# A routed-expert kernel whose pair loops are written out, with one semaphore per expert group

## Chip, cores and metric

The kernel runs on one core of a Trainium2 chip. The metric is the device time of one execution in microseconds (us).

## The reference

A block of 1024 tokens with 256 features passes three stages, each added to its input:

```python
x = x + 0.5 * ffn(layernorm(x))       # router, 32 experts, 4 of them per token, and a shared expert
x = x + attn(layernorm(x))            # time mix and channel mix, with their own layer norms
x = x + 0.5 * ffn(layernorm(x))       # the same feed-forward weights again
```

```python
def ffn(flat):
    scores = sqrt(softplus(flat @ router_w.T))
    idx = top_k(scores + expert_bias, 4)
    probs = scores at idx, divided by their sum
    for e in range(32):
        g, u = clip(flat @ gate_w[e].T, -7, 7), clip(flat @ up_w[e].T, -7, 7)
        out += probs[:, e] * ((silu(g) * u) @ down_w[e].T)
    return out + the same for a shared expert, without probs
```

Everything is float32; the experts' inner width is 128.

## The kernel before

Tokens are computed only by the experts that they chose. `mixture(f)` runs once for each of the two feed-forward stages (f = 0 and 1), and each engine has its own part of it. The 4096 chosen slots (1024 tokens times 4) are sorted by expert and cut into 32 tiles of 128 slots. A "pair" is one tile with one expert that has slots in it; there are at most 32 + 31 = 63 pairs (`NPAIR`). Which expert and which tile pair j has is known only at run time, and stands in two small tables, `e_tab` and `t_tab`.

Ahead of the pairs lie the layer norm, the router's logits (L465), the choice of four experts, the rank of each slot (L484 to L493), and an "inversion": one-hot matmuls (L503) that turn "slot of a token" into "token of a slot". Between the eight token tiles of the inversion TensorE runs filler matmuls (`warm`, L444). The result `x_row` releases GpSimd, which gathers the token rows of each tile by an indirect DMA (L385) into a ring of four buffers. In the first stage the layer-normed tokens are turned for TensorE in two groups of four tiles (L452), ScalarE copies them from PSUM (L738), and the logits of a group follow.

A pair j takes these steps on the engines:

- TensorE turns the gated hidden tile of pair j (L551), turns the gathered rows of tile j + 4 as long as there are tiles left (L526), runs the gate-up matmuls of pair j + 2 (L542), and the down projection of pair j (L556). Weights are picked by an expert number in a register.
- ScalarE copies the turned hidden tile (L802), keeps the turned tile j + 4 (L788), copies the tile that pair j + 3 needs (L798), by a tile number in a register, and applies silu to the gate of pair j + 2 (L806).
- VectorE clips the gate-up result of pair j + 2 (L1126), adds the down projection of pair j to its tile's rows (L1146), and gates the hidden tile of pair j + 2 (L1132).

Pairs 0 to 28 or so, in which a tile is still turned, are called turning pairs here, the others plain pairs. On each engine the pairs stand as four written-out pairs, then rounds of eight in a loop with a run-time counter (`Fori`), then a tail of three. At the head of each round one instruction loads the round's numbers into registers: twelve on TensorE (L534) and VectorE (L1136), eight on ScalarE (L791). Waits compare a semaphore with a register that is computed from the counter.

SyncE issues all direct DMAs from one queue in the order of its program. The experts' weights come in four groups of eight experts, 3 MB each, on one semaphore:

```python
            experts(0)
            store_rows(0)
            experts(1)

            sp.wait_ge(experts_in, 2 * GROUP_DONE)
            experts(2)

            sp.wait_ge(experts_in, 3 * GROUP_DONE)
            experts(3, 1)
```

The second argument of `experts` makes its four pieces wait for that pair's add, and two pairs more for each piece. TensorE waits for groups 0 and 1 ahead of the first pair, and for a further group at the head of each turning round.

Of the kernel before, what the change touches and what calls it, by code (L numbers as in the profile page):

```python
# [34 lines left out]
UNROLL = 8  # L35
GROUP, PIECE = 8, 2
GROUP_DONE = 16 * 2 * (GROUP // PIECE)
PEELED = 4
TURN_ROUNDS = (ST - 4 - PEELED) // UNROLL
ROUNDS = (NPAIR - 3 - PEELED) // UNROLL  # L40

assert UNROLL == GROUP and PEELED + 2 + UNROLL <= 2 * GROUP and GROUP * (TURN_ROUNDS + 1) == E
assert TURN_ROUNDS * UNROLL == ST - 4 - PEELED and ROUNDS * UNROLL == NPAIR - 3 - PEELED
# [9 lines left out]
TURN_BANKS = ((0, 2), (0, 6, 6))  # L53
# [25 lines left out]
def macaron_block(nc, x, router, bias, wgu, wd, vecs, wsq, wkey, wval, out):  # L79
# [8 lines left out]
    with ExitStack() as ctx:  # L88
# [26 lines left out]
        upper_e = sb("upper_e", [E, E])  # L115
# [9 lines left out]
        ones_f = sb("ones_f", [E, P])  # L125
# [111 lines left out]
        shared_in, experts_in, attn_in = sem("shared_in"), sem("experts_in"), sem("attn_in")  # L237
# [4 lines left out]
        rows_turned, turned_copied = sem("rows_turned"), sem("turned_copied")  # L242
# [30 lines left out]
        def _(sp):  # L273
# [7 lines left out]
            def experts(group, first_pair=None):  # L281

                for n in range(0, GROUP, PIECE):
                    if first_pair is not None:
                        sp.wait_ge(y_added, first_pair + n)
                    these = slice(GROUP * group + n, GROUP * group + n + PIECE)
                    sp.dma_start(w_gu[:, these], wgu[:, these]).then_inc(experts_in, 16)
                    sp.dma_start(w_d[:, these], wd[:, these]).then_inc(experts_in, 16)
# [149 lines left out]
        def _(pe):  # L438
# [7 lines left out]
            def turn_tokens(f, group):  # L446

                lo, hi = NORM_GROUPS[f][group]
# [6 lines left out]
            def logits(f, group):  # L455

                lo, hi = NORM_GROUPS[f][group]
                pe.wait_ge(turned_copied, KD * (FIRST_NORM[f] + group + 1))
# [20 lines left out]
            def mixture(f):  # L479
# [17 lines left out]
                def invert(part, done):  # L497
                    for t in range(NT):
# [7 lines left out]
                        if part == 0 and t < NT - 1:  # L506
                            warm(6, 5)
# [3 lines left out]
                warm(8, 5)  # L511
# [26 lines left out]
                def gate_up(j, u, e):  # L538

                    due = pe.lower_val(j + (base + 1))  # L540
# [12 lines left out]
                def down(j, u, e):  # L553

                    due = pe.lower_val(j + (base + 1))
                    pe.matmul(bank[5 + u][:, 0:D], hidT[:, u, :], w_d[:, bass.ds(e, 1), :], start=True, stop=True) \  # L556
                        .wait_op(hidT_copied, due, "sem-ge").then_inc(y_done, 1)
# [19 lines left out]
                if f == 0:  # L577

                    pe.wait_ge(experts_in, 2 * GROUP_DONE)
# [3 lines left out]
                e = experts_of(0, 4)  # L583
                warm(16)
                turn_x(0, 0, nth(0))
                gate_up(0, 0, e[2])
# [3 lines left out]
                gate_up(1, 1, e[3])  # L590
# [10 lines left out]
                e = experts_of(last - 2, 8)  # L601
                turn_hid(last - 2, last % 2)
                gate_up(last, last % 2, e[4])
                down(last - 2, last % 2, e[2])
                for j in range(last - 1, NPAIR):
# [3 lines left out]
                    down(j, j % 2, e[j - last + 4])  # L609
# [120 lines left out]
        def _(act):  # L730
            def copy_turned(n, lo, hi, b0, scale=None, shift=None):

                for k in range(KD):
# [9 lines left out]
            def copy_tokens(f, group):  # L743
                copy_turned(FIRST_NORM[f] + group, *NORM_GROUPS[f][group], TURN_BANKS[f][group])
# [23 lines left out]
            def mixture(f):  # L768
# [25 lines left out]

                def copy_x(kept, u, t):

                    act.wait_ge(xsT_kept, kept)
                    nc.scalar.copy(xsT[:, u:u + 1], xsT_all[:, bass.ds(t, 1)]).then_inc(xsT_copied, 1)  # L798
# [9 lines left out]
                def pairs(at, count, keep):  # L808

                    t = tiles_of(at + 4, count)  # L810
                    for v in range(count):
                        copy_hid(at + v, v % 2)
                        if keep:
                            keep_x(at + (v + 4), v % 2)
                        copy_x(at + (f * ST + v + 4) if keep else ST * (f + 1), (v + 1) % 2, t[v])
# [563 lines left out]
```

## Time and profile before

| | |
|---|---|
| time, median of 3 runs | 452.57 us (450.47 to 453.05) |
| the profiled execution | 450.1 us, span 448.3 us, mean granted TensorE clock 0.943 |
| busy share of the span | TensorE 83%, its weight loads 65%, VectorE 63%, ScalarE 46%, GpSimd 40% |
| chain that ended last, by engine | TensorE 66%, VectorE 13%, DMA 7%, issue 5%, ScalarE 4%, GpSimd 3% |
| its largest lines | L542 24%, L556 12%, L657 6%, L664 6% |
| instruction queues | q8: 12 packets, 0.20 MB; q14: 12 packets, 0.10 MB; 0.2% of 16 engines each |

In the profile PE is TensorE's matmuls, PEld its weight loads (they overlap the matmuls), DVE is VectorE, ACT ScalarE, POOL GpSimd and SP SyncE; a q behind an engine's name is its sequencer. The chain of waits is followed back from the last instruction, at each step to what released it. "issue" is time in which an engine waited for nothing that the profile shows. PEclk is the granted TensorE clock as a share of 2.4 GHz.

### The profile page before, as it was taken

The numbers are of one execution on the slowest core, as the hardware profiler recorded it, in microseconds if no ns is written. First come the engines' busy times: TensorE is split into PE (matmuls) and PEld (weight loads), VectorE is DVE, ScalarE is ACT, GpSimd is POOL, SyncE is SP. The second block draws the span as 40 slices with busy tenths as digits, with TensorE's granted clock in tenths as the row PEclk, the third lists the DMA queues.
The fourth block names the chain that finished last, engine by engine and source line by source line (L and its number), as shares of the span: only waits on it lengthen the run. The fifth ranks groups of instructions, "written<-read, shape, count | busy, mean of one in ns | idle before, by whom it ended". The sixth has DMA issues, their size and how long they took to land.

```text
span 448.3 us, 7597 instructions
## 1 busy us (share of the span) xinstructions
PE 372.7 (83%) x2132; PEld 289.8 (65%) x2133; DVE 283.2 (63%) x765; ACT 207.5 (46%) x605; POOL 179.3 (40%) x204
## 2 busy tenths in 40 slices
PE   5986999999999229796999999879799999999800
PEld 5674788877777226454478557749588888777600
DVE  5375667677777688986036304548366677777757
ACT  1652666555554105719413544245366665555231
POOL 5008855306666253830011000103875522657634
PEclk9999999999999859998999999979899999999955
DMA  7975774612222660000000100000322210222295
GB/s 250 405 273 215 230 266 150 203 45 82 82 82 94 195 213 5 0 1 0 0 1 0 47 1 0 33 16 19 86 86 72 80 37 24 94 82 83 94 295 174
DMA packets 25560, 46.11 MB, mean 103 GB/s; under 512 B 3648, under 2 KB 16064, under 8 KB 25536
## 3 DMA queue, kind: packets, MB, share of 16 engines
q1 hardware_dynamic: 19392, 29.03, 19.2%
q0 software_dynamic: 6144, 16.79, 11.3%
q8 instruction: 12, 0.20, 0.2%
q14 instruction: 12, 0.10, 0.1%
HBM read 34.27 MB, written 11.53 MB: 102 GB/s over the span
## 4 chain that ended last, share of the span: by engine, by line
PE 66%; DVE 13%; DMA 7%; issue 5%; ACT 4%; POOL 3%; SPq 1%; ACTq 0%; DVEq 0%; POOLq 0%
PE bank L542 24%; PE bank L556 12%; PE bank L657 6%; PE bank L664 6%; DVE x_tok L1197 4%; PE bank L636 4%; PE bank L551 4%; DMA arena<-n_rows,x_row 3%; PE bank L444 3%; PE bank L526 3%; DMA arena<-y_rows 3%; DVE bn L976 2%; PE bank L465 1%; POOL arena L385 1%; DVE arena L1221 1%
## 5 line engine op out<-in xcount | busy, mean ns | idle before, releaser
L542 PE MATMUL bank<-w_gu,arena 128*128 x504 | 132.1, 385 | 3.1 <-ACT arena L798 2.0
L542 PEld LDWEIGHTS bank<-w_gu,arena 128*128 128x128 f32 x504 | 86.4, 191 | 14.8 <-ACT arena L798 3.3
L385 POOL DMA_INDIRECT arena<-n_rows,x_row x64 | 64.6, 1009 | 77.5 <-DVE x_row L1097 44.9
L399 POOL DMA_INDIRECT y_rows<-arena,y_row x64 | 62.7, 980 | 62.3 <-DVE arena L1146 59.6
L1146 DVE SCALAR_TENSOR_TENSOR arena<-arena,again,bank 128x256 f32 x126 | 60.6, 481 | 27.2 <-PE bank L556 26.2
L1126 DVE TENSOR_SCALAR arena<-bank 128x256 f32<-128x256 f32 x126 | 53.5, 425 | 37.3 <-PE bank L542 35.1
L556 PE MATMUL bank<-w_d,arena 128*128 x252 | 75.5, 381 | 0.7 <-ACT arena L802 0.7
L806 ACT ACTIVATE arena<-arena 128x128 f32<-128x128 f32 x126 | 39.0, 310 | 76.6 <-DVE arena L1126 76.6
L375 POOL TENSOR_TENSOR rstd<-var_eps,neg_half 128x4 f32<-128x4 f32 (+1 forms) x11 | 11.6, 1063 | 104.1 <-DVE var_eps L989 91.3
L556 PEld LDWEIGHTS bank<-w_d,arena 128*128 128x128 f32 x252 | 47.2, 190 | 8.8 <-ACT arena L802 2.5
L798 ACT COPY arena<-arena 128x256 f32 x124 | 50.6, 408 | 0.0
L444 PE MATMUL bank<-upper,ones 128*128 128x128 bf16 x450 | 33.7, 238 | 20.1 <-DVE var_eps L1215 15.4
L1132 DVE SCALAR_TENSOR_TENSOR arena<-arena,owned 128x128 f32<-128x128 f32 x126 | 44.3, 351 | 6.7 <-ACT arena L806 6.2
L444 PEld LDWEIGHTS bank<-upper,ones 128*128 128x128 bf16 x450 | 30.5, 109 | 20.9 <-DVE var_eps L1215 15.8
L551 PE MATMUL bank<-ident,arena 128*128 128x128 f32 x126 | 35.3, 280 | 9.2 <-issue 9.2
L802 ACT COPY arena<-bank 128x128 f32<-128x128 f32 x126 | 31.6, 251 | 12.4 <-PE bank L551 12.4
L1197 DVE SCALAR_TENSOR_TENSOR x_tok<-arena,prob,x_tok 128x256 f32<-128x256 f32 x48 | 26.9, 596 | 9.1 <-DMA arena<-y_rows 8.5
L551 PEld LDWEIGHTS bank<-ident,arena 128*128 128x128 f32 x126 | 17.8, 141 | 19.5 <-issue 13.3
L526 PE MATMUL bank<-ident,arena 128*128 128x128 f32 x128 | 25.0, 280 | 4.6 <-DMA arena<-n_rows,x_row 4.6
L664 PE MATMUL bank<-w_val,arena 128*128 128x256 f32 x128 | 28.1, 379 | 0.0
L657 PE MATMUL bank<-arena,w_key 128*128 128x512 f32 x64 | 27.8, 592 | 0.0
L788 ACT COPY arena<-bank 128x256 f32 (+1 forms) x64 | 23.8, 374 | 7.6 <-PE bank L526 7.6
(158 smaller groups left out, 454.2 us busy)
## 6 DMA issues: line engine op xcount, KB each, us to landing
w_gu<-in_wgu SPq DMA_DIRECT2D x16, 512.0 KB
arena<-y_rows SPq DMA_DIRECT2D x16, 512.0 KB, 6.0
w_d<-in_wd SPq DMA_DIRECT2D x16, 256.0 KB
n_rows<-n_tok SPq DMA_DIRECT2D x4, 512.0 KB, 5.8
w_sq<-in_wsq SPq DMA_DIRECT2D x5, 256.0 KB, 2.7
x_tok<-in_x SPq DMA_DIRECT2D x2, 512.0 KB, 4.2
arena<-n_rows,x_row POOLq DMA_INDIRECT x64, 2.8
w_key<-in_wkey SPq DMA_DIRECT2D x2, 512.0 KB, 3.7
```

What stands on the lines that cost most here:

```text
L385: nc.gpsimd.indirect_dma_start(out=xs[:, s % XRING, :], out_offset=None, in_=n_dram, in_offset=bass.IndirectOffsetOnAxis(ap=x_row[:, s:s + ...
L399: nc.gpsimd.indirect_dma_start(out=y_dram, out_offset=bass.IndirectOffsetOnAxis(ap=y_row[:, s:s + 1], axis=0), in_=y_all[:, s, :], in_offs ...
L444: pe.matmul(bank[b][:, 0:P], ones[:], upper[:], start=True, stop=True)
L542: mm = pe.matmul(bank[2 + u][:, 0:2 * I], xsT[:, u, k, :], w_gu[:, bass.ds(e, 1), k, :], start=(k == 0), stop=(k == KD - 1))
L551: pe.transpose(bank[4][:, 0:P], hid[:, u, :], ident[:]).then_inc(hid_turned, 1)
L556: pe.matmul(bank[5 + u][:, 0:D], hidT[:, u, :], w_d[:, bass.ds(e, 1), :], start=True, stop=True) \
L657: mm = pe.matmul(bank[KEY_BANKS[n % 4]][:], w_key[:, k, b * P:(b + 1) * P], xc[:, 1, k, :], start=(k == 0), stop=(k == KD - 1))
L664: mm = pe.matmul(bank[b0 + t // 2][:, t % 2 * D:(t % 2 + 1) * D], kkT[:, c, t * P:(t + 1) * P], w_val[:, c, :], start=(c == 0), stop=(c == ...
L798: nc.scalar.copy(xsT[:, u:u + 1], xsT_all[:, bass.ds(t, 1)]).then_inc(xsT_copied, 1)
L1126: nc.vector.tensor_scalar(guc[:, u, :], bank[2 + u][:, 0:2 * I], -ALPHA, ALPHA, ALU.max, ALU.min).then_inc(clipped, 1)
L1146: nc.vector.scalar_tensor_tensor(out=y_t, in0=y_t, scalar=again[:, bass.ds(j, 1)], in1=bank[5 + u][:, 0:D], op0=ALU.mult, op1=ALU.add).the ...
L1197: ins = nc.vector.scalar_tensor_tensor(out=x_tok[:, t, :], in0=outputs, scalar=prob[:, t, k:k + 1], in1=x_tok[:, t, :], op0=ALU.mult, op1= ...
```

## The change

- The run-time loops over pairs become straight code for all 63 pairs on TensorE, ScalarE and VectorE. Semaphore waits compare with constants.
- Expert and tile numbers are loaded one at a time (`CHUNK = 1`), just ahead of their first use, instead of eight or twelve at the head of a round.
- A tile is turned three pairs ahead of its pair (`LEAD = 3`) instead of four, on TensorE and ScalarE. ScalarE's copy for pair j + 3 then waits for the keep-copy of the same tile just ahead of it.
- Each expert group has its own semaphore. SyncE issues group 2 without a wait, and group 3 from the add of pair 8 on instead of pair 1; the attention weights follow eight pairs later than before. TensorE waits for group g at pair 8g.
- Between the inversion's tiles two fillers stand instead of six, behind it two instead of eight, and the eight between the first token groups go.
- In the first stage tokens are turned in four groups of two tiles, the first group's logits go ahead of the third group's turn, and VectorE takes two of the eight copies from PSUM.
- Five small tables of the counting matmuls become float16.

```diff
-UNROLL = 8
 GROUP, PIECE = 8, 2
-PEELED = 4
+GROUPS = E // GROUP
+CHUNK = 1
+LEAD = 3
...
+TURN_GROUPS = (((0, 2), (2, 4), (4, 6), (6, 8)), NORM_GROUPS[1])
+TURN_BANKS = ((0, 2, 5, 0), (0, 6, 6))
+DVE_TURNS = (2, 3)
...
-        upper_e = sb("upper_e", [E, E])
+        upper_e = sb("upper_e", [E, E], F16)
-        ones_f = sb("ones_f", [E, P])
+        ones_f = sb("ones_f", [E, P], F16)
-        cnt_rep = sb("cnt_rep", [E, P])
+        cnt_rep = sb("cnt_rep", [E, P], F16)
-        begun = sb("begun", [E, NPAIR + 1])
+        begun = sb("begun", [E, NPAIR + 1], F16)
...
# SyncE
             experts(1)
-
-            sp.wait_ge(experts_in, 2 * GROUP_DONE)
             experts(2)
-
-            sp.wait_ge(experts_in, 3 * GROUP_DONE)
-            experts(3, 1)
+            experts(3, GROUP)
...
-                sp.wait_ge(y_added, GROUP + 2 * n + 1)
+                sp.wait_ge(y_added, 2 * GROUP + 2 * n + 1)
...
# TensorE
-                            warm(6, 5)
+                            warm(2, 5)
...
-                warm(8, 5)
+                warm(2, 5)
...
+                    if f == 0 and j % GROUP == 0 and j < E:
+                        pe.wait_ge(experts_in[j // GROUP], GROUP_DONE)
...
-                            mm.wait_op(xsT_copied, due, "sem-ge")
+                            mm.wait_op(xsT_copied, j + base + 1, "sem-ge")
...
-                def pairs(at, count, turn):
-
-                    e = experts_of(at, count + 4)
-                    for v in range(count):
-                        turn_hid(at + v, v % 2)
-                        if turn is not None:
-                            turn_x(v, v % XRING, turn + 16 * (v // XRING))
-                        gate_up(at + (v + 2), v % 2, e[4 + v])
-                        down(at + v, v % 2, e[2 + v])
+                def pairs(count):
+
+                    for j in range(count):
+                        turn_hid(j, j % 2)
+                        if j + LEAD < ST:
+                            turn_x(j + LEAD, (j + LEAD) % XRING, nth(j + LEAD))
+                        gate_up(j + 2, j % 2, expert_of(j + 2))
+                        down(j, j % 2, recent[j])
...
-                pe.wait_ge(xsT_kept, f * ST + 2)
-                turn_x(3, 3, nth(3))
-                pairs(0, PEELED, nth(4))
-                with pe.Fori(0, TURN_ROUNDS) as i:
-
-                    pe.wait_ge(experts_in, i * GROUP_DONE + 2 * GROUP_DONE)
-                    pairs(i * UNROLL + PEELED, UNROLL, i * (16 * UNROLL // XRING) + nth(4 + PEELED))
-                with pe.Fori(TURN_ROUNDS, ROUNDS) as i:
-                    pairs(i * UNROLL + PEELED, UNROLL, None)
+                pairs(NPAIR - 3)
...
             turn_tokens(0, 0)
-            warm(8)
             turn_tokens(0, 1)
             pe.wait_ge(router_in, 32)
-            for half in range(2):
-                logits(0, half)
+            logits(0, 0)
+            turn_tokens(0, 2)
+            turn_tokens(0, 3)
+            for group in range(1, 4):
+                logits(0, group)
...
# ScalarE
+                def pairs(count):
+
+                    for j in range(count):
+                        copy_hid(j, j % 2)
+                        if j + LEAD < ST:
+                            keep_x(j + LEAD, (j + LEAD) % 2)
+                        copy_x(f * ST + min(j + 4, ST), (j + 1) % 2, j + 3)
+                        silu(j + 2, j % 2)
...
                 keep_x(0, 0)
                 keep_x(1, 1)
+                keep_x(2, 0)
                 for j in range(2):
-                    keep_x(2 + j, j)
-                    copy_x(f * ST + j + 2, 1 - j, t[2 + j])
+                    copy_x(f * ST + j + 2, 1 - j, j + 1)
                     silu(j, j)
...
# VectorE
-                pairs(0, PEELED, f == 0)
-                with dve.Fori(0, ROUNDS) as i:
-                    pairs(i * UNROLL + PEELED, UNROLL)
+                for j in range(NPAIR - 3):
+                    clip(j + 2, j % 2)
+                    add_y(j, j % 2, f == 0 and j == 0)
+                    gate(j + 2, j % 2)
```

`expert(j)` and `tile(j)` are new: each loads the number of pair j into a register when the program first asks for it, and `recent` keeps the last three experts for the down projections.

## Rows read from the trace of the kernel before

**Rows 1.** Chain of waits, turning pairs; columns: start us, us, what

```profile
62.23 0.87 PE bank L542 x4
...
63.86 0.86 PE bank L542 x4
...
65.15 0.59 issue
...
66.30 0.87 PE bank L542 x4
```

**Rows 2.** Chain of waits, plain pairs

```profile
114.72 0.87 PE bank L542 x4
...
116.13 0.86 PE bank L542 x4
...
117.43 0.83 issue
...
118.58 0.98 PE bank L542 x4
```

**Rows 3.** Line L534, whole execution, then 310 to 312 us

```profile
L534 PEldq TENSOR_LOAD <-e_tab x20: 342/852/1074, 34.7 to 417.6; - x20
...
L534 PEldq TENSOR_LOAD <-e_tab x1: 342/342/342, 310.9 to 310.9; - x1
```

**Rows 4.** Line L551; ns min/median/max, first to last start us, forms

```profile
L551 PE MATMUL bank<-ident,arena x63: 272/273/325, 43.9 to 145.4; 128*128 128x128 f32 x63
...
L551 PE MATMUL bank<-ident,arena x63: 272/273/417, 319.9 to 421.4; 128*128 128x128 f32 x63
```

**Rows 5.** Timeline, a plain pair; start us, us, instruction [idle before <-releaser]

```profile
114.84 0.48 DVE L1146 SCALAR_TENSOR_TENSOR arena<-arena,again,bank 128x256 f32 x1 [0.20 <-PE bank L556]
...
115.24 0.35 DVE L1132 SCALAR_TENSOR_TENSOR arena<-arena,owned 128x128 f32<-128x128 f32 x1
...
115.64 0.14 PEld L551 LDWEIGHTS bank<-ident,arena 128*128 128x128 f32 x1
...
115.86 0.73 PEld L542 LDWEIGHTS bank<-w_gu,arena 128*128 128x128 f32 x4
```

**Rows 6.** Timeline, VectorE's add of a turning pair

```profile
64.12 0.48 DVE L1146 SCALAR_TENSOR_TENSOR arena<-arena,again,bank 128x256 f32 x1 [0.56 <-PE bank L556]
```

**Rows 7.** Timeline, a turning pair, ScalarE's copy and TensorE's weight loads

```profile
62.63 0.41 ACT L798 COPY arena<-arena 128x256 f32 x1
...
63.59 0.73 PEld L542 LDWEIGHTS bank<-w_gu,arena 128*128 128x128 f32 x4
```

**Rows 8.** Chain of waits ahead of the loops

```profile
12.55 3.51 PE bank L465 x32
...
31.16 0.13 PE bank L503 x4
31.28 0.34 PE bank L444 x6
...
33.79 5.55 DMA arena<-n_rows,x_row
...
313.19 3.51 DMA arena<-n_rows,x_row
```

**Rows 9.** Waits of SyncE's DMA queue; us in total, times, longest

```profile
SPq L287 <- DMA w_d<-in_wd: 9.5, 1, 9.5
```

**Rows 10.** Windows; us, busy us (x instructions) by engine, PEclk, DMA share, GB/s

```profile
14.00:26.00 12.00, 11.41 (x64) 6.78 (x64) 6.77 (x36) 6.58 (x12) 0.00 (x0) 1.00 1.04 398
26.00:28.00 2.00, 2.00 (x39) 1.99 (x36) 1.83 (x14) 0.00 (x0) 0.00 (x0) 1.00 0.16 60
220.00:240.00 20.00, 20.00 (x80) 14.24 (x79) 6.75 (x15) 3.91 (x7) 3.34 (x2) 1.00 0.00 1
300.00:303.00 3.00, 3.00 (x22) 2.29 (x21) 1.67 (x12) 0.00 (x0) 0.00 (x0) 0.50 0.00 0
```

**Rows 11.** Timeline, ScalarE's products of the inversion

```profile
28.51 2.45 ACT L780 ACTIVATE arena<-arena,token_no 128x128 f16<-128x128 f16 x8 [2.90 <-DVE arena L1085]
```

More of the change, by code:

```diff
@@ L236, in macaron_block @@
         router_in, vec_in = sem("router_in"), sem("vec_in")
-        shared_in, experts_in, attn_in = sem("shared_in"), sem("experts_in"), sem("attn_in")
+        shared_in, attn_in = sem("shared_in"), sem("attn_in")
+        experts_in = [sem(f"experts_in{group}") for group in range(GROUPS)]
         pool_const, pool_step = sem("pool_const"), sem("pool_step")
@@ L446, in turn_tokens @@
             def turn_tokens(f, group):
-                lo, hi = NORM_GROUPS[f][group]
+                lo, hi = TURN_GROUPS[f][group]
                 pe.wait_ge(rows_normed, NT * f + hi)
@@ L608, in mixture @@
                         shared_down(f, 0)
-                    down(j, j % 2, e[j - last + 4])
+                    down(j, j % 2, recent[j])
                 for b in range(1, 4):
@@ L743, in copy_tokens @@
             def copy_tokens(f, group):
-                copy_turned(FIRST_NORM[f] + group, *NORM_GROUPS[f][group], TURN_BANKS[f][group])
+                copy_turned(FIRST_TURN[f] + group, *TURN_GROUPS[f][group], TURN_BANKS[f][group],
+                            parts=(0,) if f == 0 and group in DVE_TURNS else range(KD))
             def exps(f, group):
@@ L793, in tiles_of, with tile @@
                         skip_runtime_bounds_check_because="a tile's number is a count of at most ST - 1 boundaries")[1]
+                numbers = {}
+                def tile(j):
+                    if j not in numbers:
+                        first = j // CHUNK * CHUNK
+                        values = tiles_of(first + 1, min(CHUNK, NPAIR - first))
+                        numbers.clear()
+                        numbers.update({first + n: value for n, value in enumerate(values)})
+                    return numbers[j]
                 def copy_x(kept, u, t):
                     act.wait_ge(xsT_kept, kept)
-                    nc.scalar.copy(xsT[:, u:u + 1], xsT_all[:, bass.ds(t, 1)]).then_inc(xsT_copied, 1)
+                    nc.scalar.copy(xsT[:, u:u + 1], xsT_all[:, bass.ds(tile(t), 1)]).then_inc(xsT_copied, 1)
                 def copy_hid(j, u):
@@ L806, in silu @@
                     nc.scalar.activation(sg[:, u, :], guc[:, u, 0:I], ACT.Silu).then_inc(silu_done, 1)
[L808 to L815, printed above, removed]
-                        silu(at + (v + 2), v % 2)
+                def pairs(count):
[5 more added lines that the diff above has]
+                        silu(j + 2, j % 2)
                 act.wait_ge(sh_h_ready, 2 * (f + 1))
                 act.wait_ge(pairs_ready, f + 1)
-                t = tiles_of(0, 4)
                 act.wait_ge(xs_turned, f * ST + 1)
@@ L906, in key_silu @@
                     nc.scalar.activation(kkT[:, b, :], bank[KEY_BANKS[n % 4]][:], ACT.Silu).then_inc(kk_silu, 1)
-            for group in range(2):
+            for group in range(4):
                 copy_tokens(0, group)
@@ L1138, in tiles_of, with tile, add_y @@
                         skip_runtime_bounds_check_because="a tile's number is a count of at most ST - 1 boundaries")[1]
-                def add_y(j, u, t, first=False):
-                    y_t = y_all[:, bass.ds(t, 1), :].rearrange("p a d -> p (a d)")
+                numbers = {}
+                def tile(j):
+                    if j not in numbers:
+                        first = j // CHUNK * CHUNK
+                        values = tiles_of(first + 1, min(CHUNK, NPAIR - first))
+                        numbers.clear()
+                        numbers.update({first + n: value for n, value in enumerate(values)})
+                    return numbers[j]
+                def add_y(j, u, first=False):
+                    y_t = y_all[:, bass.ds(tile(j), 1), :].rearrange("p a d -> p (a d)")
                     if not first:
@@ L1151, in mixture @@
                     gate(j, j)
-                def pairs(at, count, first=False):
-                    t = tiles_of(at, count + 4)
-                    for v in range(count):
-                        clip(at + (v + 2), v % 2)
-                        add_y(at + v, v % 2, t[1 + v], first and v == 0)
-                        gate(at + (v + 2), v % 2)
-                pairs(0, PEELED, f == 0)
-                with dve.Fori(0, ROUNDS) as i:
-                    pairs(i * UNROLL + PEELED, UNROLL)
+                for j in range(NPAIR - 3):
+                    clip(j + 2, j % 2)
+                    add_y(j, j % 2, f == 0 and j == 0)
+                    gate(j + 2, j % 2)
                 last = NPAIR - 1
-                t = tiles_of(last - 2, 4)
                 clip(last, last % 2)
-                add_y(last - 2, last % 2, t[1])
+                add_y(last - 2, last % 2)
                 gate(last, last % 2)
-                add_y(last - 1, (last - 1) % 2, t[2])
-                add_y(last, last % 2, t[3])
+                add_y(last - 1, (last - 1) % 2)
+                add_y(last, last % 2)
                 dve.wait_ge(scores_chosen, NT * (f + 1))
```

74 lines of the change are left out of this document (42 added, 32 removed).

## The prediction

> **What bounds the kernel now.** I read the page first (its rows stand in the table above), then the chain of waits in the two expert loops, then the windows and the transfers ahead of each loop. The page gives TensorE 66% of the chain, and its two largest lines are the loop's matmuls, L542 and L556. The chain of a turning pair shows TensorE alone: gate-up matmuls start at 62.23 and again at 63.86, a pair each 1.63 us, with no wait between [rows 1]. A plain pair (no tile left to turn) takes 116.13 - 114.72 = 1.41 us in the same way [rows 2]. Both are the sum of TensorE's own matmuls, so inside a round TensorE is full. Between rounds it isn't: 63.86 to 66.30 is 2.44 us, 116.13 to 118.58 is 2.45 us, each with a piece "issue" in it, 0.59 and 0.83 us, in which TensorE has no instruction [rows 1, 2]. That is the round's end: a branch, then a load of twelve expert numbers on TensorE's sequencer, median 852 ns [rows 3].
>
> From the first to the last pair a mixture takes 145.4 - 43.9 = 101.5 us, and the second one 421.4 - 319.9 = 101.5 us [rows 4]. Ahead of each loop lies a chain of small steps that ends in the first gather of token rows; I come to it in B.
>
> **A. The loops written out.** Branches and batch loads go. At full pace 62 intervals, 29 turning and 33 plain, take 29 x 1.63 + 33 x 1.41 = 93.8 us [rows 1, 2]. So 7.7 us of each mixture are breaks and the slow first pair, 15.4 us in both. In their place each pair loads one number on TensorE (two pairs ahead of its down projection), one on ScalarE and one on VectorE.
>
> Price of a single load: four numbers took 342 ns, twelve 852 ns, so 64 ns a number on a base of 86 ns, and one costs about 0.15 us; with the hand-over to the next instruction I take 0.21 us. On TensorE it stands behind the hidden transpose, which waits for VectorE's gate, and in front of the gate-up weights. In a plain pair the gate ends at 115.24 + 0.35 = 115.59, the transpose's weights go out at 115.64, and the gate-up weights are due at 115.86 [rows 5]. Of these 0.22 us some part is today's address arithmetic; I put the free cover at half, 0.11 us. So 0.10 us of the load sticks out at first. A stall also delays the next transpose against its gate, which gives the same amount of cover back, so about half stays: 0.05 us x 33 x 2 = 3.3 us. Ends: nothing, if the arithmetic shrinks with the register waits gone; the whole 0.21 us on 66 plain pairs, 13.9 us.
>
> In a turning pair two more transposes stand ahead and the same load is covered. VectorE's load falls between its clip and the wait for the down projection (the clip ends, then 0.20 us idle [rows 5]), and I price it at nothing.
>
> By the Trainium skill (Runtime: NRT & Kernel Launch, "Instruction fetch mechanics") a register load costs about 200 ns a register even in bulk; this trace shows 64 ns a number behind the base. By the page's figure the load with its hand-over would be 0.26 us instead of 0.21, the stall 0.075 us a pair, and the sum 1.7 us worse. The trace's figure is used.
>
> Straight code also has to be fetched. VectorE hiccups once where new code arrives: its add waits 0.56 us at 64.12 instead of 0.20 [rows 5, 6]. I take three of these 0.36 us among the plain pairs of a mixture, 2.0 us in both; ends 0 and 4.
>
> Lead three instead of four: the number of transposes is the same, but ScalarE's copy of the tile now follows its own keep-copy of that very tile. Today's copy is done at 62.63 + 0.41 = 63.04 and needed at 63.59 [rows 7]; the added wait costs it some 0.2 us of these 0.55. Behind it stands only the activation, which waits for VectorE's clip. Nothing in the sum; if that cover were gone, the excess would be paid on 58 turning pairs. A term: 15.4 - 3.3 - 2.0 = 10.1 us.
>
> **B. Start of the first mixture.** The first gather starts at 33.79 and lands after 5.55 us; the same gather of the second mixture takes 3.51 us [rows 8]. The difference is expert group 2: SyncE waited 9.5 us for groups 0 and 1 [rows 9]; the stream ran at 398 GB/s up to 26 us and at 60 GB/s up to 28 [rows 10], and only then came group 2, with the gather behind it. Without the wait group 2 follows group 1 directly: 3.1 MB at 398 GB/s is 7.9 us, from about 26.5 to about 34.5 (an estimate). Group 3 moves to pairs 8 to 14, away from the first gathers; it is due at pair 22, eight pairs of 1.63 us behind its last piece.
>
> The gather itself starts earlier. Turning the first tokens in four groups lets a quarter of the logits (3.51 us in all [rows 8]) run while VectorE still normalises, and eight fillers go: 1.0 us, ends 0 and 1.4. In the inversion a tile takes 0.13 us of matmuls and 0.34 us of six fillers [rows 8]; with two fillers 0.24 us, which over eight tiles would give 1.8 us, but ScalarE's products end at 28.51 + 2.45 = 30.96 [rows 11], so 1.2 us remain. The half-precision count matmuls lie on this path too; I take nothing for them. The gather is issued at 33.79 - 2.2 = 31.6, and lands a good microsecond behind group 2, at about 35.7 instead of 39.3. B: 3.5 us; ends 2.0 (earlier issue, same delay) and 4.5.
>
> **C. Start of the second mixture.** No transfers there. The inversion's fillers are TensorE-bound, 1.8 us of saving, and the first pair no longer stands behind a fourth turned tile; I take 2.2 us, ends 1.0 and 4.0.
>
> Sum: 10.1 + 3.5 + 2.2 = 15.8 us off the profiled execution's 450.1, so 434.3. The median of the runs shown is 452.57, 2.5 us above that execution; for a median I forecast **436** (436.8, rounded down because one run, 450.47, lies at the profiled execution's level). Its own range: 428.5 (no stall, no hiccup, upper ends of B and C: 8.1 better) to 442 (twice the stall, lower ends of B and C: 6 worse).
>
> **Rivals.**
> - *The load is paid in full.* Each plain pair 0.21 us longer: 436 + 10.6 = 447. For it: the gate-up weights have at most 0.22 us [rows 5]. Against: the period then stretches, which gives cover back. 0.15.
> - *The clock falls.* Fewer fillers leave TensorE emptier just before the loops. From 300 to 303 us the granted clock was 0.50, which is 1.2 GHz, after TensorE had been waiting for the router's choice [rows 10]. The first mixture doesn't show such a fall ahead of its loop today. A fall in its first pairs doubles some 3 us of matmuls: 436 + 3 = 439. The Trainium skill (TensorE: Matmul & The Clock Gate, "HAM oscillation") says that idle gaps put TensorE back to half rate, which the second mixture's start agrees with. 0.12.
> - *ScalarE's copy becomes the bound of turning pairs.* It decides once the new wait costs more than 0.55 us; at 0.65 us it is 0.1 x 58 = 6 us: 442. 0.07.
> - *Slower: code fetch.* If each fetched block stopped TensorE and VectorE as long as a packet of the instruction queue takes (0.2% of 16 engines over 448 us in 12 packets, about 1.2 us), some 20 new blocks (an estimate, below the 24 packets of today's two instruction queues) would cost 24 us in place of the 5.3 us of stalls and hiccups: 436 - 5.3 + 24 = 455. It decides from 1.1 us a block. Against: from 220 to 240 us TensorE runs straight code at 20.00 of 20.00 us busy [rows 10]. 0.07.
> - *No net change.* VectorE's load isn't hidden and its chain (add, gate, transpose: 114.84 to 115.64 [rows 5]) sets the plain pair; at 0.24 us more on 66 pairs, 16 us, the gain is gone: 452. 0.04.
>
> **Numbers.** The forecast's own case has 0.55. Range 428 to 448: it takes in the forecast, the paid load, the clock and ScalarE's copy, 0.89 together, less what of them falls beyond the ends. A measurement of this kernel tells about 0.5% (2.3 us) from no change. Faster by more: 0.89. Within: 0.04. Slower: 0.07.
>
> **What would show it.** Right: the intervals of L551 have no 2.4 us steps, turning pairs stay 1.63, plain ones lie at 1.41 to 1.50, the first L526 of mixture one is near 36 us, and SyncE has no wait on the experts' DMA. Wrong: plain pairs of 1.6 us with idle "issue" ahead of L542's weight loads (load paid); 0.50 clock in 36 to 45 us; idle ahead of L542 released by ScalarE's copy in turning pairs; gaps at regular counts of instructions, with instruction packets beside them. A total above 448 with none of these would mean that the breaks were never the bound.

## The result and the profile after

The changed kernel takes 439.84 us (median; 439.27 to 440.20), the kernel before, on the same chip, 451.52 (450.25 to 453.05). The ratio is 0.9739, 95% interval 0.9699 to 0.9778: faster by 2.6%. The runs further down were taken on several chips: each ratio is to the kernel before on the same chip, and runs of different chips are set against each other by their ratios. The forecast was 436 with a range of 428 to 448. The profiled executions stand at 439.27 and 450.1 us, so 10.8 us went where 15.8 were forecast.

The page of the changed kernel; the gate-up matmuls are L545 now (L542 before), the hidden transpose L554 (L551), the expert number's load L536 (L534), ScalarE's copy L819 (L798) and its keep-copy L798 (L788), VectorE's gate L1146 (L1132). In the edited kernels further down the lines move by a few, as the gate to L1148:

```profile
span 437.5 us, 7121 instructions
...
q8 instruction: 18, 0.29, 0.3%
q14 instruction: 19, 0.16, 0.1%
...
L545 PE MATMUL bank<-w_gu,arena 128*128 x504 | 136.2, 393 | 3.8 <-ACT arena L819 2.2
L545 PEld LDWEIGHTS bank<-w_gu,arena 128*128 128x128 f32 x504 | 85.6, 189 | 25.7 <-issue 11.7
...
L819 ACT COPY arena<-arena 128x256 f32 x124 | 50.2, 405 | 28.6 <-ACT arena L798 26.1
```

Two rows ask for attention: 25.7 us of idle time ahead of the gate-up weights, with "issue" as the largest part, and 26.1 us in which ScalarE's copy waits for its own keep-copy. Only one of them turns out to cost time.

Where the 10.8 us come from is read from the first and last hidden transpose of each mixture, as in [rows 4]; the third row is the 34 transposes of the first mixture's plain pairs:

```profile
L554 PE MATMUL bank<-ident,arena x63: 272/273/331, 41.8 to 141.5; 128*128 128x128 f32 x63
...
L554 PE MATMUL bank<-ident,arena x63: 272/273/331, 311.3 to 410.3; 128*128 128x128 f32 x63
...
L554 PE MATMUL bank<-ident,arena x34: 272/273/331, 90.4 to 141.5; 128*128 128x128 f32 x34
```

| | before | after | gain | forecast |
|---|---|---|---|---|
| A, both loops, first to last pair | 101.6 + 101.5 | 99.7 + 99.0 | 4.4 | 10.1 |
| B, start to the first pair | 43.86 | 41.78 | 2.1 | 3.5 |
| C, last pair of one mixture to the first of the next | 174.43 | 169.78 | 4.65 | 2.2 |
| behind the last pair | 26.97 | 27.26 | -0.3 | 0 |

So A is short by 5.7 us, B by 1.4, and C gives 2.45 more. The row of the plain pairs says where A is short: 33 intervals in 51.05 us are 1.547 us for a plain pair, not the 1.41 of [rows 2] and not the 1.46 that the forecast's stall would give. The turning pairs stand at 1.63, as in [rows 1]:

```profile
60.92 0.87 PE bank L545 x4
...
62.55 0.87 PE bank L545 x4
...
64.18 0.87 PE bank L545 x4
```

No 2.4 us steps at the ends of rounds are left. But each plain pair now looks like this in the timeline:

```profile
110.03 0.35 DVE L1146 SCALAR_TENSOR_TENSOR arena<-arena,owned 128x128 f32<-128x128 f32 x1
...
110.56 0.14 PEld L554 LDWEIGHTS bank<-ident,arena 128*128 128x128 f32 x1
...
110.88 0.73 PEld L545 LDWEIGHTS bank<-w_gu,arena 128*128 128x128 f32 x4 [0.18 <-issue]
```

The expert number's load of this pair, and under it all of the execution's (ns min/median/max, first and last start):

```profile
L536 PEldq TENSOR_LOAD <-e_tab x1: 298/298/298, 110.4 to 110.4; - x1
...
L536 PEldq TENSOR_LOAD <-e_tab x126: 295/304/538, 37.0 to 406.8; - x126
```

The gate ends at 110.38, the load starts at 110.4 and takes 298 ns, and the gate-up weights go out at 110.88: 0.50 us behind the gate, where it was 115.86 - 115.59 = 0.27 us in [rows 5]. The 126 loads have a median of 304 ns.

### The profile page after: what moved, and what is told of

The parts are those of the page before. It is cut to its first block, busy times and chain, and to the rows that moved or that the text cites. A ratio compares the mean times of both kernels' runs of the same rounds, so it can differ in the third digit from the quotient of the medians.

```text
span 437.5 us, 7121 instructions
## 1 busy us (share of the span) xinstructions
PE 370.5 (85%) x2048; PEld 283.7 (65%) x2048; DVE 284.2 (65%) x766; ACT 215.2 (49%) x606; POOL 178.3 (41%) x204
## 4 chain that ended last, share of the span: by engine, by line
PE 67%; DVE 13%; DMA 8%; ACT 6%; issue 3%; POOL 2%; SPq 1%; ACTq 0%; DVEq 0%; POOLq 0%
PE bank L545 27%; PE bank L558 12%; PE bank L664 6%; PE bank L671 6%; DVE x_tok L1214 5%; DMA arena<-n_rows,x_row 4%; PE bank L528 3%; PE bank L643 3%; PE bank L554 3%; DMA arena<-y_rows 3%; PE bank L441 2%; DVE arena L1238 2%; PE bank L467 2%; DVE bn L990 1%; DMA y_rows<-arena,y_row 1%
## 5 line engine op out<-in xcount | busy, mean ns | idle before, releaser
L545 PE MATMUL bank<-w_gu,arena 128*128 x504 | 136.2, 393 | 3.8 <-ACT arena L819 2.2
L545 PEld LDWEIGHTS bank<-w_gu,arena 128*128 128x128 f32 x504 | 85.6, 189 | 25.7 <-issue 11.7
L1171 DVE SCALAR_TENSOR_TENSOR arena<-arena,again,bank 128x256 f32 x126 | 60.5, 480 | 26.1 <-PE bank L558 26.0
L1140 DVE TENSOR_SCALAR arena<-bank 128x256 f32<-128x256 f32 x126 | 53.5, 424 | 35.7 <-PE bank L545 34.1
L819 ACT COPY arena<-arena 128x256 f32 x124 | 50.2, 405 | 28.6 <-ACT arena L798 26.1
L1146 DVE SCALAR_TENSOR_TENSOR arena<-arena,owned 128x128 f32<-128x128 f32 x126 | 44.3, 352 | 3.9 <-ACT arena L827 3.9
L441 PE MATMUL bank<-upper,ones 128*128 128x128 bf16 x374 | 28.9, 239 | 20.1 <-DVE var_eps L1232 15.4
L441 PEld LDWEIGHTS bank<-upper,ones 128*128 128x128 bf16 x374 | 25.5, 109 | 21.1 <-DVE var_eps L1232 15.8
L554 PE MATMUL bank<-ident,arena 128*128 128x128 f32 x126 | 34.5, 274 | 0.0
L671 PE MATMUL bank<-w_val,arena 128*128 128x256 f32 x128 | 28.1, 379 | 0.0
L671 PEld LDWEIGHTS bank<-w_val,arena 128*128 128x128 f32 x128 | 24.3, 190 | 3.6 <-issue 0.5
L528 PE MATMUL bank<-ident,arena 128*128 128x128 f32 x128 | 24.5, 274 | 1.8 <-DMA arena<-n_rows,x_row 1.7
L798 ACT COPY arena<-bank 128x256 f32<-128x256 f32 x64 | 23.9, 375 | 2.7 <-PE bank L528 2.6
```

The costliest lines, as they stand in the source:

```text
L441: pe.matmul(bank[b][:, 0:P], ones[:], upper[:], start=True, stop=True)
L554: pe.transpose(bank[4][:, 0:P], hid[:, u, :], ident[:]).then_inc(hid_turned, 1)
L671: mm = pe.matmul(bank[b0 + t // 2][:, t % 2 * D:(t % 2 + 1) * D], kkT[:, c, t * P:(t + 1) * P], w_val[:, c, :], start=(c == 0), stop=(c == ...
L819: nc.scalar.copy(xsT[:, u:u + 1], xsT_all[:, bass.ds(tile(t), 1)]).then_inc(xsT_copied, 1)
L1140: nc.vector.tensor_scalar(guc[:, u, :], bank[2 + u][:, 0:2 * I], -ALPHA, ALPHA, ALU.max, ALU.min).then_inc(clipped, 1)
L1171: nc.vector.scalar_tensor_tensor(out=y_t, in0=y_t, scalar=again[:, bass.ds(j, 1)], in1=bank[5 + u][:, 0:D], op0=ALU.mult, op1=ALU.add).the ...
```

## Theory and rivals

Theory A: the load of a single number takes twice what the forecast put in, and it lies on a loop that spans two pairs: gate of pair j, load, gate-up of pair j + 2, clip, activation, gate of pair j + 2. That loop took 3.02 us at this place, 1.51 a pair, against 1.41 of TensorE's own work; half of what the load adds is paid on each plain pair. Theory B: the plain pairs are slow for what straight code brings otherwise (fetch, register arithmetic, the other engines' loads). A third theory comes from the page: ScalarE's wait for its keep-copy, which lead three brought, holds TensorE up.

## The load moved

The load ahead of the hidden transpose, and so ahead of the wait for the gate:

```diff
+                        e = expert_of(j + 2)
                         turn_hid(j, j % 2)
...
-                        gate_up(j + 2, j % 2, expert_of(j + 2))
+                        gate_up(j + 2, j % 2, e)
...
```

> Edit: TensorE loads the expert number of pair j+2 ahead of pair j's hidden transpose, so ahead of the wait for VectorE's gate, and no longer behind it. Theory A (the load's place): in the changed kernel a one-number load takes 0.30 us (median of 126), not 0.15, and stands between the end of the gate and the gate-up weights (110.377 to 110.876 us, 0.50 us; 0.27 us in the kernel before). It lies on a loop that runs over two pairs, gate, load, gate-up, clip, activation, gate again, 3.02 us, so half of it is paid on each plain pair. With the load ahead the loop falls to about 2.8 us, TensorE's own 1.41 us bounds the plain pairs again: 66 plain pairs from a mean of 1.547 to 1.41 to 1.45 us, 6 to 9 us less, 431 to 434 us. Theory B (straight code as such: fetch, register arithmetic, the loads of ScalarE and VectorE): plain pairs stay near 1.55, 438.5 to 441 us.

Measured: 433.16 us (432.63 to 434.15), ratio to the kernel before 0.9583 (0.9558 to 0.9608). The timeline of a plain pair:

```profile
110.31 0.35 DVE L1148 SCALAR_TENSOR_TENSOR arena<-arena,owned 128x128 f32<-128x128 f32 x1
...
110.71 0.14 PEld L554 LDWEIGHTS bank<-ident,arena 128*128 128x128 f32 x1
...
110.81 0.73 PEld L545 LDWEIGHTS bank<-w_gu,arena 128*128 128x128 f32 x4
```

The load of this pair, and the hidden transposes of the first mixture's plain pairs, each from the view of its line:

```profile
L536 PEldq TENSOR_LOAD <-e_tab x1: 302/302/302, 110.1 to 110.1; - x1
...
L554 PE MATMUL bank<-ident,arena x34: 272/273/330, 90.6 to 137.7; 128*128 128x128 f32 x34
```

The load is as long as before, but it starts at 110.1, while the gate has yet to run, and the gate-up weights follow the gate's end (110.66) after 0.15 us. The 33 intervals take 47.08 us, 1.427 each. The same number of instructions of straight code, the same loads on ScalarE and VectorE, and 0.12 us less per pair: theory A holds, B falls for all but 1.427 - 1.407 = 0.02 us a pair (1.407 is the kernel before inside a round, six pairs in 8.44 us).

The load between gate-up and down projection, a pair earlier:

```diff
-                        gate_up(j + 2, j % 2, expert_of(j + 2))
-                        down(j, j % 2, recent[j])
+                        gate_up(j + 2, j % 2, recent[j + 2])
+                        e = recent[j]
+                        expert_of(j + 3)
+                        down(j, j % 2, e)
...
+                expert_of(2)
                 pairs(NPAIR - 3)
...
```

> Edit: TensorE loads the number of pair j+3 behind the gate-up matmuls of pair j and ahead of its down projection, a pair early. Theory A: there the sequencer waits for ScalarE's copy of the hidden tile anyway, so the 0.30 us are hidden: 431 to 434 us, plain pairs 1.41 to 1.45. If the free slot there is shorter than the load, some 0.05 us a pair stay, 434 to 436. Theory B: 438.5 to 441 us.

Measured: 432.79 us (430.81 to 434.90), ratio 0.9560 (0.9529 to 0.9592), plain pairs 1.426 us. Either place does; what counts is that the load isn't behind the gate's semaphore.

## The load doubled

```diff
                     recent[j] = expert(j)
+                    experts_of(j + 2, 1)
```

> Edit: behind each expert number's load TensorE loads the same number once more and uses it for nothing. Theory A: 0.36 us more with its hand-over on the two-pair loop, so 0.18 us on each of 66 plain pairs, 12 us; turning pairs have some 0.25 us of cover and lose 0 to 0.1 us on 58 pairs: 450 to 457 us. Theory B: the load is covered, 440 to 442 us.

Measured: 440.04 us (438.81 to 442.94), ratio 0.9736 (0.9705 to 0.9767). It looks like theory B, but the trace has 126 loads on TensorE, as many as the changed kernel: a load whose value nobody uses was not in the program that ran. The run says nothing on the load; it is a second execution of the changed kernel under another name. A second load whose value is used:

```diff
-                        gate_up(j + 2, j % 2, expert_of(j + 2))
-                        down(j, j % 2, recent[j])
+                        e = expert_of(j + 2)
+                        d = experts_of(j + 2, 1)[0]
+                        gate_up(j + 2, j % 2, e)
+                        down(j, j % 2, d)
```

> Edit: in the same place as the changed kernel's load, TensorE loads a second number per pair, that of pair j, and the down projection uses it in place of the one kept in a register. Theory A (the load lies on a loop of two pairs, gate to gate): 0.30 us and a hand-over, 0.35 us, half of it per plain pair: 66 x 0.17 = 11 us; turning pairs, whose queue holds two more transposes, have some 0.25 us of cover, 0 to 0.1 us on 58 pairs: 450 to 457 us. Theory B (loads are covered): 439 to 442 us.

Measured: 453.99 us (453.26 to 456.99), ratio 1.0045 (1.0026 to 1.0065): the whole gain is gone. All loads of this kernel on TensorE, and then the timeline of a plain pair:

```profile
L536 PEldq TENSOR_LOAD <-e_tab x246: 293/300/553, 36.9 to 424.3; - x123
```

```profile
110.24 0.35 DVE L1148 SCALAR_TENSOR_TENSOR arena<-arena,owned 128x128 f32<-128x128 f32 x1
...
110.84 0.14 PEld L554 LDWEIGHTS bank<-ident,arena 128*128 128x128 f32 x1
...
111.59 0.51 PEld L545 LDWEIGHTS bank<-w_gu,arena 128*128 128x128 f32 x3 [0.61 <-issue]
```

The gate ends at 110.59 and the gate-up weights wait until 111.59; 0.61 us of that is "issue". Plain pairs take 1.728 and 1.719 us in the two mixtures, 0.18 more than with one load: half of 0.35, as the loop over two pairs has it. Turning pairs rise by 0.08, from 1.67 to 1.74: there the first load is covered, the second only in part. Zero, one and two loads behind the gate give plain pairs of 1.43, 1.55 and 1.72 us.

## Lead four

```diff
-LEAD = 3
+LEAD = 4
...
                 gate_up(1, 1, expert_of(1))
+                pe.wait_ge(xsT_kept, f * ST + 2)
+                turn_x(3, 3, nth(3))
...
-                keep_x(2, 0)
                 for j in range(2):
+                    keep_x(2 + j, j)
                     copy_x(f * ST + j + 2, 1 - j, j + 1)
```

> Edit: tiles turned four pairs ahead of their use, the rest of the changed kernel as it is. The prediction's step (lead three adds nothing): steady turning pairs 1.63 us in both; the slow first pairs (1.71, 1.98, 1.93 and 1.83, 1.86 us) may go, 1.5 us, and each loop starts behind one more turned tile, 1 us: 438.5 to 441 us. Rival (ScalarE's copy, which in the changed kernel waits 0.43 us for its own keep-copy in each turning pair, holds TensorE up): 434 to 437 us.

Measured: 441.48 us (440.52 to 442.03), ratio 0.9757 (0.9732 to 0.9783); the interval overlaps that of the changed kernel, so the two leads can't be told apart, and certainly no 3 to 6 us come back. The steady turning pair, from the chain of waits, is the same:

```profile
60.49 0.86 PE bank L545 x4
...
62.11 0.87 PE bank L545 x4
...
63.74 0.86 PE bank L545 x4
```

So L819's 26.1 us of idle time on the page of the changed kernel cost nothing in the steady pairs. How near it came shows in the timeline of the changed kernel:

```profile
61.83 0.41 ACT L819 COPY arena<-arena 128x256 f32 x1 [0.43 <-ACT arena L798]
...
62.29 0.73 PEld L545 LDWEIGHTS bank<-w_gu,arena 128*128 128x128 f32 x4
```

The copy is done at 62.24, 0.05 us ahead of the gate-up weights that need it; in the kernel before it was 0.55 us [rows 7]. The cover just held. The slow intervals at the very start (1.71, 1.98 and 1.93 us in the first mixture, 1.83 and 1.86 in the second) went with lead four, but its first interval became 2.47 and 2.46.

## The starts: fillers, expert group 2, the third tile

The old number of fillers (six and eight instead of two and two) in the inversion:

```diff
-                            warm(2, 5)
+                            warm(6, 5)
...
-                warm(2, 5)
+                warm(8, 5)
```

> Edit: six and eight fillers in the inversion again, the rest of the changed kernel as it is. By the prediction's working the first gather is issued 1.2 us later in the first mixture and 1.8 us later in the second: 439.8 + 3.0 = 442.5 to 443.5 us. Rival (the start hangs on the third gather and TensorE's clock, and the fillers keep the clock up): 439 to 441 us.

Measured: 444.91 us (442.48 to 446.62), ratio 0.9827 (0.9798 to 0.9857): 4.0 us slower than the changed kernel. What the fillers themselves take is read from the inversion's matmuls of the second mixture, first to last start, the changed kernel above, this one below:

```profile
L505 PE MATMUL bank<-arena x32: 188/193/208, 298.6 to 300.8; 128*128 128x32 f16 x32
```

```profile
L505 PE MATMUL bank<-arena x32: 190/193/207, 300.1 to 303.5; 128*128 128x32 f16 x32
```

That is 2.2 us against 3.4, and in the first mixture 28.0 to 30.2 against 28.1 to 31.4: 1.2 us in each. The forecast had 1.2 for the first mixture, which holds, and 1.8 for the second. There the gather starts 1.78 us later, counted from the last pair of the first mixture, but only 1.2 of them lie in the inversion; the rest lies ahead of it, where two executions of the changed kernel's program differ by as much (160.48 us from the last pair to the gather, and 161.09 in the run with the unused load). The rest of the loss shows with the clock: the first two intervals of the two mixtures take 3.14 + 1.79 and 3.20 + 1.77 us, against 1.71 + 1.98 in both with the unused load. The clock was at 0.50 in the second mixture's first pairs, and in the first mixture's (0.50 from 42.2 to 45.6 us):

```profile
308.00:312.00 4.00, 1.84 (x10) 1.13 (x8) 1.45 (x2) 1.02 (x3) 3.26 (x3) 0.98 0.27 79
312.00:316.00 4.00, 3.09 (x10) 2.24 (x9) 0.82 (x2) 1.41 (x5) 3.62 (x6) 0.50 0.27 85
316.00:320.00 4.00, 4.00 (x16) 3.23 (x15) 1.61 (x5) 2.06 (x8) 2.29 (x4) 0.67 0.22 66
```

(Windows; the column ahead of the last two is the granted clock: 0.50 is 1.2 GHz.) From 308 to 312 TensorE was busy for 1.84 of 4 us; the clock fell behind that.

Expert group 2 kept away from the first gathers:

```diff
-            experts(2)
+            experts(2, 1)
             experts(3, GROUP)
```

> Edit: SyncE issues expert group 2 piece by piece behind pairs 1, 3, 5 and 7 (group 3 behind 8 to 14 as in the changed kernel), so that no weights move while the first tokens are gathered. By the prediction's step B the first gather is held up by group 2: it then takes some 3.5 us instead of 5.4, and the first mixture's loop starts 1 to 2 us earlier: 438 to 439 us. Rival (from the first gather's issue to the first pair there are 10 us in both mixtures of both kernels, 10.06 and 10.08 before, 10.28 and 9.30 after, with or without weights moving, as the third gather sets it): no change, 439.3 to 440.5 us, loop start within 0.5 us.

Measured: 441.51 us (440.40 to 443.33), ratio 0.9767 (0.9742 to 0.9791); not faster than the changed kernel. The chain of the two first mixtures, the changed kernel above, this one below:

```profile
30.42 0.20 DVE x_row L1111
...
31.51 5.45 DMA arena<-n_rows,x_row
...
37.00 0.45 PE bank L528 x2
```

```profile
33.47 2.64 PE bank L441 x32
36.10 0.24 PE bank L528 x2
```

Without the stream the gather no longer stands in the chain: its packets had all moved by 34.0 us. But the first tile is turned only at 36.10, because TensorE works off the 32 fillers that stand ahead of it until then, at half clock for the first of them. The first pair starts 0.98 us earlier (40.80), and the first mixture's loop gives 0.76 back: with group 2's pieces beside them three gathers are late there (intervals of 2.07, 2.00 and 2.13 us). The rest of the difference, 1.4 us, lies between the two mixtures, where executions differ anyway (see C below). Both theories were half right: the stream does hold the gather up, and it didn't pay to move it.

On the kernel with the load between, the second tile turned ahead of the first gate-up and the third behind the second:

```diff
-                gate_up(0, 0, expert_of(0))
                 turn_x(1, 1, nth(1))
-                pe.wait_ge(xsT_kept, f * ST + 1)
-                turn_x(2, 2, nth(2))
+                gate_up(0, 0, expert_of(0))
                 gate_up(1, 1, expert_of(1))
+                pe.wait_ge(xsT_kept, f * ST + 1)
+                turn_x(2, 2, nth(2))
...
-                keep_x(2, 0)
                 for j in range(2):
+                    if j == 1:
+                        keep_x(2, 0)
```

> Edit on the kernel that loads between gate-up and down: at each start the second tile is turned ahead of the first gate-up, and the third tile, which needs the third gather, behind the second gate-up; ScalarE keeps the third tile behind its first copy. If the third gather sets the start: the second gate-up follows the first directly, 1.3 us earlier, in both mixtures: 432.8 - 2.6 = 430 us. If the first gather or TensorE's fillers set it: 432 to 433 us.

Measured: 431.20 us (430.68 to 432.95), ratio 0.9532 (0.9509 to 0.9554). From the first gather to the first pair it is 1.17 and 1.07 us shorter than in the kernel that it starts from, but the first interval grows from 1.71 to 2.86 us in both mixtures. The two cancel. What remains is 0.0028 in the ratio, 1.3 us, with intervals that overlap. It is the fastest of all, 4.7% below the kernel before; against the kernel with the load between it isn't decided.

Fewer fillers ahead of the first tile, on the kernel with the load between and on the last one:

```diff
-                warm(16)
+                warm(4)
                 pe.wait_ge(pairs_ready, f + 1)
-                warm(16)
+                warm(4)
```

> Edit on the kernel that loads between gate-up and down: 4 and 4 fillers ahead of the first turned tile in place of 16 and 16. If the fillers, at half clock there (32 took 3.42 us in the second mixture with the load ahead), hold the first tile up: it is turned 1.5 us earlier, but the third gather still sets the second gate-up, so 431.5 to 433 us. If fewer fillers let the clock fall into the first pairs: 434 to 436 us.

Measured: 435.38 us (434.69 to 437.91), ratio 0.9644 (0.9609 to 0.9679).

> Edit on the kernel with the third tile turned behind the second gate-up: 4 and 4 fillers ahead of the first turned tile in place of 16 and 16. With the third gather out of the way the fillers are next: first tile 1 to 1.5 us earlier, not ahead of the second gather's landing, 1 us in each mixture: 431.2 - 2 = 429 us. If the second gather or the first pairs' long intervals (2.86 us) take it back: 431 to 432 us. If the clock falls into the first pairs: 433 to 435 us.

Measured: 433.35 us (432.50 to 434.73), ratio 0.9603 (0.9568 to 0.9638). So 3.8 and 3.2 us slower, by the ratios, than the same kernels with 32 fillers. The first pair came 1.67 and 1.82 us later (43.57 and 42.33 us), not earlier. The windows of the first of the two show the clock in its first pairs:

```profile
36.00:40.00 4.00, 3.00 (x9) 2.14 (x10) 0.20 (x1) 0.65 (x2) 3.12 (x4) 0.50 0.26 73
40.00:44.00 4.00, 2.91 (x10) 2.04 (x8) 0.76 (x3) 1.66 (x5) 3.02 (x4) 0.50 0.22 66
44.00:48.00 4.00, 4.00 (x17) 3.36 (x17) 1.98 (x6) 2.09 (x8) 2.29 (x3) 0.75 0.19 59
```

In the changed kernel the clock fell as well, at 31.9, but was back at 35.3, under the fillers, while TensorE waited for the gather anyway. That the clock falls behind idle stretches and is then paid for in the next work is what the Trainium skill says (TensorE: Matmul & The Clock Gate, "HAM oscillation"); the windows here agree, with 0.50 where the fillers were taken out and 1.00 from 36 to 44 us in the changed kernel.

## Why the prediction held, and which of its steps failed

- **What bounds the kernel, and the breaks**: right. The steps of 2.4 us are gone, turning pairs stay at 1.63 us, and TensorE's own 1.41 us is the floor of the plain pairs: the kernel with the load ahead reaches 1.427. But the breaks of 7.7 us a mixture took in the slow first intervals, which stayed (see the turning pairs).
- **The price of a single load** is the step that failed and cost most. "One costs about 0.15 us" came from a straight line through four numbers (342 ns) and twelve (852 ns) [rows 3]. One number takes 304 ns: the line doesn't hold below four. The place, the cover and the half came out. With 0.30 us and the same hand-over the load takes 0.36 us (so it does in the run with two loads, from the start of one, 110.63, to the next, 110.99); less the free cover of 0.11 this leaves 0.25; "about half stays" gives 0.125 us on each of 66 pairs, 8.3 us instead of 3.3. Measured is 1.547 - 1.427 = 0.12 us, 7.9 us over the 66. The doubled load shows the same half. The Trainium skill has a rule that speaks of this (DMA: Bandwidth & Descriptors, "Latency and other measured facts"): a `tensor_load` has a floor, which it puts at about 600 ns. The TENSOR_LOAD rows of these runs show a floor, but at half of that, 295 to 304 ns; and what the Trainium skill says of a register's load elsewhere (Runtime: NRT & Kernel Launch, "Instruction fetch mechanics"), by which the prediction worked out 0.26 us with the hand-over, is given there for the loads of a program's preamble; it was nearer to the 0.36 than the 0.21 taken, and still 0.10 short.
- **Rival "the load is paid in full"** had the right place and too hard a rule. In full would be 0.36 us a pair; a third of it was paid.
- **Hiccups of code fetch**: 2.0 us forecast for both loops; with the load out of the way all that plain pairs lose against 1.407 is 66 x 0.02 = 1.3 us. The rival that code fetch costs as long as its packets falls: 37 instruction packets instead of 24, and no stalls of a microsecond in the plain pairs. The rival "no net change" falls too: VectorE's load took 304 to 308 ns in the median, but stays where it was in the kernel with the load ahead, whose plain pairs take 1.427 us.
- **Turning pairs** had no term. The first mixture's take 1.68 us in the mean, the second's 1.65, 2 us in both over a steady 1.63: the slow intervals at the start, and one of 2.32 us, where a gather was late (timeline of the changed kernel, a tile's transposes):

```profile
72.30 0.20 PEld L528 LDWEIGHTS bank<-ident,arena 128*128 128x128 f32 x2 [0.53 <-DMA arena<-n_rows,x_row]
```

  Another execution of the same program (the run with the unused load) didn't have that one. With the load's 4.6 us more and 0.7 us less of hiccups this makes 5.9 us, against the 5.7 by which A fell short.
- **Lead three, nothing in the sum**: right. That ScalarE's copy becomes the bound falls; but the cover of 0.55 us lost 0.50, not 0.2, so it held by 0.05, and the rival was nearer than its 0.07 says.
- **B**: the earlier issue was right in its sum (33.79 to 31.51, 2.28 us; forecast 2.2) and not in its parts. The inversion gave the 1.2 us; the logits ended 0.7 us earlier (16.05 to 15.36), not 1.0; and the counting matmuls with float16 tables, taken at nothing, gave 0.4 us (from the first of them to the slot numbers 1.94 us instead of 2.34). The 0.7 was luck in part: in the run with the unused load, the same program, the logits ended at 16.30 and the gather started at 32.44. Then, the gather was to land a good microsecond behind group 2, itself in at about 34.5. It did land with group 2, but the size was wrong: the transfers thin out at 34.0, and the last piece, issued at 24.54, takes 13.0 us and lands at 37.5 (timeline, then the DMA issues):

```profile
24.54 1.08 SPq L289 DMA_DIRECT2D w_d<-in_wd  x1
...
w_d<-in_wd SPq DMA_DIRECT2D x1, 256.0 KB, 13.0
```

  The gather landed at 36.96, 5.45 us after its issue, about as long as before. In the runs with the load ahead, the unused load and the old fillers it was issued 0.9 to 1.2 us later and landed at 36.3 to 36.8, each time 0.3 to 0.4 us behind that last piece. A landing at 35.7 would have been worth at most 0.8 us here: the fillers end at 36.2, and the first tile is turned at 37.00.
- **C** went past its upper end of 4.0, and its terms were off. The fillers gave 1.2 us and not 1.8 (the inversion, to its result, took 3.56 us before and 2.41 after). From the gather to the first pair it is 0.78 us, where 0.4 was forecast. The largest part had no term: from the choice of experts to the slot numbers 3.98 us became 2.18, with 0.59 us less between them and the inversion and 0.33 less ahead of the choice, 4.65 in all. One of the counting matmuls, in the kernel before, the changed kernel and the run with the unused load:

```profile
299.97 1.22 PE L491 MATMUL bank<-upper_e,cnt_rep 32*128 32x256 f32 x2
```

```profile
294.83 0.28 PE L493 MATMUL bank<-upper_e,cnt_rep 32*128 32x256 f16 x1
```

```profile
295.18 0.39 PE L493 MATMUL bank<-upper_e,cnt_rep 32*128 32x256 f16 x1
```

  Two things changed here, the tables (float16, taken at nothing) and the clock. Before, the clock stood at half from 298.0 to 304.8 us, over these matmuls and nearly all of the 40 fillers behind them, up to the inversion (300 to 303 us of it in [rows 10]); in the changed kernel the fall came earlier, in the shared expert's matmuls:

```profile
288.00:292.00 4.00, 4.00 (x6) 1.51 (x5) 1.63 (x14) 3.17 (x10) 0.00 (x0) 0.59 0.00 1
...
300.00:304.00 4.00, 2.38 (x59) 2.06 (x57) 3.82 (x13) 3.21 (x7) 1.73 (x2) 1.00 0.06 13
```

  In the run with the unused load, the same program again, it stood at half from 293.2 to 296.7 us, and the same stretch took 3.14 us: between 3.98 and 2.18, which would put about 0.8 us down to the tables and 1.0 to the clock. That is read from two executions and not tested by itself. In the five other runs that leave C's stretch as it is (unused load, load ahead, load between, two loads, group 2) it took 170.3 to 172.6 us, so the 169.78 of the profiled execution is the shortest of six, and part of the excess is luck. What decides where the clock falls stays open.
- **Rival "the clock falls"**: not in the first pairs of the profiled execution, where it was 1.00 from 36 to 44 and from 304 to 320 us. The runs with other numbers of fillers show that it can.

The time fell into the forecast's own range because the load's 5 us were inside the ends that had been kept for it. That B and C missed in opposite directions, so that the total missed by 5.0 us and not more, was luck. (The lower end of the own range is 427.9 by its terms, 436 - 8.1, and not 428.5.)

## What to carry to other kernels

A small cost has to be measured at its own size: a line through larger ones misses the floor, and the floor is what per-step code pays. Before pricing a stall, follow the loop that it lies on: here it spanned two pairs, so half of it was paid, and a row of 26 us of idle time lay on no such loop in the steady pairs and cost nothing there. An instruction that needs nothing from a semaphore belongs ahead of the wait for it: moving one line was worth 7 us.

## What was not expected of the hardware

- A register load from the table takes 304 ns for one number and 342 for four: the first is nearly the whole price. Twelve take 852.
- The first gather landed at 36.3 to 37.0 us in four traces, whether it was issued at 31.5 or at 32.8: it came in with the last of the expert weights. Without them beside it its packets had moved 2.6 us after its issue.
- More fillers and fewer fillers than the changed kernel has were both slower, by 4.0 and by 3.2 to 3.8 us; in both, the clock was at 0.50 in the first pairs.
